# The second attention's operand preparation read straight from PSUM, its stacks interleaved over the partitions and its parts stored by chunk

### What does this kernel compute?

```python
Q, K, V = heads(x @ Wq), heads(x @ Wk), heads(x @ Wv)      # 16 heads of 8 numbers
r = sinusoid_rel_pos(S, dk)
term1 = einsum('bhqd,bhkd->bhqk', Q, K)
term2 = einsum('bhqd,kd->bhqk', Q, r)
term3 = einsum('hd,bhkd->bhk', u, K)[:, :, None, :]
term4 = einsum('hd,kd->hk', v, r)[None, :, None, :]
scores = (term1 + term3 + rel_shift(term2 + term4)) / sqrt(dk)
out = (softmax(scores) @ V) @ Wo + bo
```

### What was edited?

- ScalarE no longer copies raw projections out. VectorE reads them in PSUM, adds the bias and multiplies by the sine or cosine table in one instruction, adds in PSUM, and subtracts from there; the projections of odd and even chunks have four banks each.
- GpSimd no longer turns; it makes all four low parts of a chunk.
- "Up" is shifted by one token when it is rounded, so that every stack is read at whole sequences.
- The term for a row's next query and key is a product of the projections already there, summed over a head's rows by a small matmul. TensorE's projections of queries and keys by token are gone.
- Parts are stored as [chunk, kind, part, row, 512 tokens]. A stack's rows are interleaved: each transfer fills 16 rows, six partitions apart. There are 15 reads for each sequence (13 before) and 3 for the constant rows (1 before).
- Both of the first two stacks are read out of chunk 0. The second takes the place of the parts of chunks 0 and 1, so it waits for chunk 1's stores. Each store is issued when its kind is done.
- The arena lies right behind buffers whose sizes put it at a multiple of 64 bytes, and grows to hold the position rows; these are made during the mixture before.

```diff
-    for c in (2 * par, 2 * par + 1):
-        store_parts(c)
-    for c in (2 * par, 2 * par + 1):
-        sp.wait_ge(b_parts[c].sem, b_parts[c].moved(N_STORE))
...
-    load_stacks(par, par)
+stack_constants(0)
+store_parts(0)
+sp.wait_ge(b_parts[0].sem, b_parts[0].moved(N_STORE))
+load_stacks(0, 0)
+store_parts(1)
+sp.wait_ge(b_parts[1].sem, b_parts[1].moved(N_STORE))
+stack_constants(1)
+load_stacks(0, 1)
+for c in range(2, NC):
+    store_parts(c)
+for c in range(2, NC):
+    sp.wait_ge(b_parts[c].sem, b_parts[c].moved(N_STORE))
```

```diff
+def rows_of(stack, pair):
+    return stack[pair:STK:2 * len(PAIRS)]
...
+for pair, (q, k) in enumerate(PAIRS):
+    load(rows_of(flat(kst[par]), pair), two(key_parts[one], k), b_stack[par])
+    for dst in (qlo, qup):
+        load(rows_of(flat(dst[par]), pair), two(query_parts[one, 0], q), b_stack[par])
+    for k_, dst in ((1, qlo), (2, qup)):
+        load(rows_of(flat(dst[par]), len(PAIRS) + pair), two(query_parts[one, k_], q), b_stack[par])
```

VectorE, for each chunk (GpSimd's two products, one sum and one subtraction of the turned query are gone):

```diff
+turn_by(PS[:, low_], other, 4, C_SIN1).then_inc(b_sin.sem, 1)
+turn_by(PS[:, other], other, 4, C_SIN2).then_inc(b_sin.sem, 1)
...
+turn_by(rest[:, 0], query, 3, C_COS1).then_inc(b_cos.sem, 1)
+turn_by(rest[:, 1], query, 3, C_COS2).then_inc(b_cos.sem, 1)
+for j, bank in enumerate((low_, other)):
+    nc.vector.tensor_tensor(PS[:, bank], rest[:, j], PS[:, bank], ALU.add).then_inc(b_turned.sem, 1)
...
+nc.vector.scalar_tensor_tensor(out=prods[...], in0=PS[:, query]..., scalar=column(2), in1=keyf[...], op0=ALU.add, op1=ALU.mult)
+nc.vector.scalar_tensor_tensor(out=rest[:, CONTENT], in0=PS[:, query], scalar=column(2), in1=part(c, CONTENT, 0), ...)
+nc.vector.tensor_tensor(rest[:, KEY], PS[:, key], part(c, KEY, 0), ALU.subtract)
+nc.vector.tensor_tensor(rest[:, LOW], PS[:, low_], part(c, LOW, 0), ALU.subtract)
+nc.vector.tensor_tensor(by_seq(rest[:, UP])[:, :, 0:SEQ - 1], by_seq(PS[:, other])[:, :, 1:SEQ], ...)
```

More of the change, by code:

```diff
@@ L35 @@
 SCALE = float(DH) ** -0.5
-RUNS = [3, 2, 1]
-NPROD = sum(RUNS)
+KEY_SLOTS = [1, 1, 0, 0, 2]
+PAIRS = ((1, 0), (1, 2), (0, 3))
+NPROD = 2 * len(PAIRS)
+CONTENT, KEY, LOW, UP = range(4)
 HALF = NPROD * DH
+PLACE = (1, 2, 0)
 STK = 2 * HALF
@@ L56 @@
 C_LAST = C_SLOT + SLOT_TILES * NE
-C_COS1 = C_LAST + NT
+C_SEL = C_LAST + NT
+C_COS1 = C_SEL + H
 C_SIN1, C_COS2, C_SIN2 = C_COS1 + SEQ, C_COS1 + 2 * SEQ, C_COS1 + 3 * SEQ
@@ L63 @@
 W_ALL = W_COL + 5
+ARENA = 28200
 class Signal:
@@ L105, in build_program @@
         xT = sb("xT", [P, TOK + P])
+        spread = sb("spread", [P, 3, NT])
+        mean_var = sb("mean_var", [P, NT, 2])
+        arena = sb("arena", [P, ARENA])
         W = sb("W", [P, W_ALL])
@@ L126, in build_program @@
         msk = sb("msk", [P, 2, HG, P], U8)
[L127 to L130, removed]
+        rowb = sb("rowb", [P, D])
         used = [0]
@@ L162, in build_program @@
         slotf, ecmp, eidf = cut(NT), cut(SLOT_TILES, NE), cut(2, SLOT_TILES)
+        rpos, rpb = cut(2, SEQ)[0:DH], cut(3, SEQ, dt=BF16)[0:DH]
         used[0] = 0
[L165 to L169, removed]
-        pb = cut(NC, 12, CH, dt=BF16)
-        used[0] = after_shared
+        stack_0 = cut(3, H, SEQ, dt=BF16)
+        before_parts = used[0]
+        pb = cut(NC, 12, CH, dt=BF16)
+        vnext, vals = cut(NT, D), cut(NT, D)
+        before_rests = used[0]
+        rests = cut(2, 4, CH)
+        keyf = cut(2, CH + 1)
+        after_rests = used[0]
+        otok, t4 = cut(2, H, 9), cut(2, D)
+        prods = xn[:, :, 0:D]
+        used[0] = before_rests
         prT = cut(2, HG, QT * P)
         vring = cut(2, QT, H * VW)
[L175 to L181, removed]
+        osb = cut(2 * HG, P)
+        assert used[0] <= after_rests
+        pr = xT[:, 0:TOK].rearrange("p (a b t) -> p a b t", a=2, b=HG)
+        used[0] = before_parts
+        stack_1 = cut(3, H, SEQ, dt=BF16)
+        assert used[0] <= before_parts + 2 * 12 * CH // 2
+        stacks = (stack_0, stack_1)
+        kst, qlo, qup = [[stack[:, j] for stack in stacks] for j in range(3)]
         on = xn[:, :, 0:D]
@@ L275, in build_program, with part, chunk_banks @@
         b_on_turn, b_on_col, b_out, b_res = signal("b_on_turn"), signal("b_on_col"), signal("b_out"), signal("b_res")
[L277 to L284, removed]
+        N_STORE = 6
+        N_CONST = 2 + len(PAIRS)
+        N_BATCH = 5 * len(PAIRS)
+        def part(c, t, j):
+            return pb[:, c, 3 * t + PLACE[j]]
+        def chunk_banks(c):
+            first = 4 * ((c + 1) % 2)
+            return range(first, first + 4)
         block = ctx.enter_context(nc.Block())
@@ L308, in _ @@
                 load(w3t[:, e], w3[e].rearrange("(k p) n -> p k n", p=P), ffn_here)
-            load(rowb[:, 0], rows[0:1, :].to_broadcast([P, D]), b_here)
-            load(rowb[:, 1], rows[1:2, :].to_broadcast([P, D]), b_here)
-            load(rpos[:, 0], positions, b_here)
+            load(rowb[:], rows[0:1, :].to_broadcast([P, D]), b_here)
             rows_v = slot_rows.rearrange("(s p) d -> s p d", p=P)
@@ L321, in ffn @@
             def ffn(f):
+                if f == 0:
+                    sp.wait_ge(ln_var[1].sem, ln_var[1].item(NC - 1))
+                    load(rpos[:, 0], positions, pos_here)
                 sp.wait_ge(f_sent[f].sem, f_sent[f].moved(NT))
@@ L351, in _ @@
                 sp.wait_ge(b_pos.sem, b_pos.item(3))
[L352 to L362, removed]
@@ L379, in load_stacks @@
[L379 to L391, removed]
@@ L393, in _ @@
-                for par in range(2):
-                    for c in (2 * par, 2 * par + 1):
-                        store_parts(c)
-                    for c in (2 * par, 2 * par + 1):
-                        sp.wait_ge(b_parts[c].sem, b_parts[c].moved(N_STORE))
[L399 to L405, removed]
-                    load_stacks(par, par)
+                for slot, j in enumerate(KEY_SLOTS):
+                    load(pos_parts[slot], rpb[:, j], b_pos_out)
@@ new lines, in stored @@
+                def stored(of_kind):
+                    return of_kind.rearrange("c p t -> p c t")
+                def store_parts(c):
+                    for k, t in enumerate((CONTENT, KEY, LOW, UP)):
+                        sp.wait_ge(b_low.sem, b_low.item(4 * c + t))
+                        if t == KEY:
+                            for first, count, j in ((0, 2, 1), (2, 2, 0), (4, 1, 2)):
+                                load(stored(key_parts[c, first:first + count]),
+                                     part(c, KEY, j).rearrange("p (a t) -> p a t", a=1).to_broadcast([P, count, CH]),
+                                     b_parts[c])
+                        else:
+                            load(stored(query_parts[c, max(k - 1, 0)]), pb[:, c, 3 * t:3 * t + 3], b_parts[c])
@@ new lines, in rows_of, with stack_constants @@
+                def rows_of(stack, pair):
+                    return stack[pair:STK:2 * len(PAIRS)]
+                def stack_constants(par):
+                    load(qup[par][STK:STK + 1], row96[0:1].rearrange("a (h t) -> a h t", h=H), b_stack[par])
+                    load(kst[par][STK:STK + 1], row96[1:2].rearrange("a (h t) -> a h t", h=H), b_stack[par])
+                    for pair, (_, k) in enumerate(PAIRS):
+                        load(rows_of(kst[par], len(PAIRS) + pair),
+                             pos_parts[k:k + 2].rearrange("c d (a t) -> (c d) a t", a=1).to_broadcast([2 * DH, H, SEQ]),
+                             b_stack[par])
@@ new lines, in load_stacks, with two, flat @@
+                def load_stacks(c, par):
+                    def two(of_kind, first):
+                        return of_kind[:, first:first + 2, :, par * SEQ:(par + 1) * SEQ].rearrange(
+                            "a c (d h) t -> (a c d) h t", d=DH)
+                    def flat(ap):
+                        return ap
+                    one = bass.ds(c, 1)
+                    for pair, (q, k) in enumerate(PAIRS):
[4 more added lines that the diff above has]
+                            load(rows_of(flat(dst[par]), len(PAIRS) + pair), two(query_parts[one, k_], q), b_stack[par])
@@ L663, in attention @@
             def attention():
[L664 to L665 removed]
+                for c in range(2):
+                    turn_tiles(2, c, lambda n: xn[:, n, 0:D])
+                pe.wait_ge(f_res[0].sem, f_res[0].item(NC - 1))
                 pe.wait_ge(pad_set.sem, pad_set.item(0))
[L667 to L672, removed]
[L673 to L686 removed]
@@ L687, in attention, with project_chunk @@
-                pe.wait_ge(b_tokd.sem, b_tokd.item(2 * (NT // 4) - 1))
-                pe.wait_ge(b_tokv.sem, b_tokv.item(2 * (NT // 4) - 1))
+                def project_chunk(c):
+                    pe.wait_ge(ln_cols[2].sem, ln_cols[2].item(0 if c == 0 else NC - 1))
+                    if c >= 2:
+                        pe.wait_ge(b_tokv.sem, b_tokv.item(2 * (c - 2) + 1))
+                        pe.wait_ge(b_rest.sem, b_rest.item(4 * (c - 2) + 3))
```

(141 more changed lines are left out.)

167 lines of the change are left out of this document (23 added, 144 removed).

### What did one profiled run look like?

How to read it: one execution, slowest core, us unless ns; L and a number is a source line. 1 busy time by engine, 2 the same in 40 slices (tenths; PEclk the granted TensorE clock), 3 DMA queues, 4 the chain that set the end, 5 groups by cost and what they waited for, 6 DMA issues and landing times.

```text
span 649.6 us, 13502 instructions
## 1 busy us (share of the span) xinstructions
PE 548.9 (84%) x4042; PEld 363.6 (56%) x4043; DVE 407.6 (63%) x1022; ACT 341.0 (52%) x734; POOL 180.7 (28%) x232
## 2 busy tenths in 40 slices
PE   2988568979999968364859999999997797999997
PEld 2322163545666545254748878778875354566654
DVE  4799774623333274995749999999995472333323
ACT  6311076223333355753648999999996622233331
POOL 0377600451222303763002121211111035133220
PEclk9999877999999996786789999999999799899999
DMA  8950000022111080249893754685200001211104
GB/s 296 343 99 0 1 1 1 26 57 35 35 36 30 10 159 9 105 154 209 232 137 68 116 81 79 90 120 82 41 3 1 1 21 60 36 34 32 35 10 131
DMA packets 79846, 48.95 MB, mean 75 GB/s; under 512 B 10980, under 2 KB 76066, under 8 KB 79804
## 3 DMA queue, kind: packets, MB, share of 16 engines
q1 hardware_dynamic: 77312, 44.26, 32.4%
q0 software_dynamic: 2496, 4.22, 1.9%
HBM read 32.17 MB, written 17.20 MB: 76 GB/s over the span
## 4 chain that ended last, share of the span: by engine, by line
PE 55%; DVE 17%; issue 8%; ACT 8%; SPq 6%; DMA 4%; POOL 1%; DVEq 0%; ACTq 0%; POOLq 0%
PE PS L610 8%; PE PS L753 7%; PE PS L590 6%; PE PS L595 6%; SPq L292 6%; PE PS L770 4%; PE PS L518 4%; PE PS L602 3%; ACT xn L1296 3%; PE PS L525 3%; DVE PS L899 3%; DVE arena L908 2%; PE PS L710 2%; PE PS L530 2%; DVE stats L853 1%
## 5 line engine op out<-in xcount | busy, mean ns | idle before, releaser
L1422 ACT ACTIVATE arena<-PS,nmax 128x256 f32<-128x256 f32 x256 | 101.3, 488 | 17.1 <-DVE nmax L1200 15.7
L1497 POOL DMA_INDIRECT token_out<-arena,slot_ids x46 | 45.2, 983 | 129.4 <-DVE arena L1055 129.4
L1196 DVE TENSOR_REDUCE mxs<-PS 128x4 f32<-128x1024 f32 x64 | 78.4, 1224 | 2.2
L1429 ACT COPY arena<-PS 128x512 f32<-128x512 f32 x128 | 70.8, 625 | 9.1 <-PE PS L753 9.1
L753 PE MATMUL PS<-C,arena 128*128 128x128 f32 x512 | 70.3, 281 | 1.1 <-ACT arena L1429 0.9
L1356 ACT COPY arena<-PS 128x512 f32<-128x512 f32 x46 | 27.0, 586 | 79.4 <-PE PS L602 79.4
L610 PEld LDWEIGHTS PS<-w3t,arena 128*128 128x128 f32 x368 | 44.5, 191 | 34.4 <-issue 34.4
L1055 DVE COPY arena<-PS 128x128 f32 (+1 forms) x46 | 13.4, 292 | 79.8 <-PE PS L610 79.8
L753 PEld LDWEIGHTS PS<-C,arena 128*128 128x128 f32 x512 | 56.5, 143 | 5.8 <-ACT arena L1422 1.0
L1193 DVE COPY_PREDICATED PS<-msk,PS 128x512 f32<-128x512 uint8 x64 | 44.1, 690 | 19.5 <-PE PS L729 8.9
L610 PE MATMUL PS<-w3t,arena 128*128 x368 | 52.6, 286 | 3.2 <-ACT arena L1356 3.2
(11 more groups left out here) (155 smaller groups left out, 1057.8 us busy)
## 6 DMA issues: line engine op xcount, KB each, us to landing
arena<-query_parts SPq DMA_DIRECT2D x32, 192.0 KB
query_parts<-arena SPq DMA_DIRECT2D x12, 384.0 KB, 3.9
w<-w_dram SPq DMA_DIRECT2D x2, 2048.0 KB, 14.3
arena<-query_parts SPq DMA_DIRECT2D x32, 128.0 KB
arena<-key_parts SPq DMA_DIRECT2D x8, 384.0 KB
slot_rows<-crow SPq DMA_DIRECT2D x2, 1483.5 KB, 12.1
arena<-slot_rows SPq DMA_DIRECT2D x46, 64.5 KB, 1.9
w3t<-w_dram SPq DMA_DIRECT2D x8, 256.0 KB, 6.4
```

The source lines that it names most:

```text
L1196: nc.vector.tensor_reduce(mxs[:, k % 2], main, AX_X, ALU.max).then_inc(s_max.sem, 1)
L1422: nc.scalar.activation(pr[:, k % 2, a], main[:, a], ACT.Exp, scale=SCALE, bias=nmax[:, (k // HG) % 2, h:h + 1]).then_inc(s_exp.sem, 1)
L1429: nc.scalar.copy(prT[:, k % 2, 2 * a:2 * a + 2].rearrange("p a t -> p (a t)"), PS[:, 5 + a])\
L1497: pool.indirect_dma_start(token_out[:, :], bass.IndirectOffsetOnAxis(ap=slot_ids[:, s:s + 1], axis=0), er[:, s], None, bounds_check=TOK - ...
```

### How long did it take before?

| what | value |
|---|---|
| time, median of 3 | 649.74 us (647.46 to 650.24) |
| the profiled execution's own time | 651.45 us |
| its span in the trace | 649.6 us |
| busy: TensorE matmul, VectorE, ScalarE, GpSimd | 548.9, 407.6, 341.0, 180.7 us |
| mean granted TensorE clock | 0.931 |
| attention b: first projection starts (L672) | 249.11 us |
| VectorE starts on chunk 0 (L1152) | 252.63 us |
| last subtraction of chunk 3 (L1166) ends | 298.95 us |
| first scores (L729) | 307.72 us |
| first scores of the second sequence (L729) | 339.83 us |
| last weight transposes of the attention (L753) start | 491.54 us |
| queue of SyncE: packets, share of 16 engines | 77312, 32.4% |

### What was expected?

The prediction took VectorE's chain over four chunks, then SyncE's queue, as the bound where the change acts. Its terms, 20 + 10 - 6 = 24 us less, gave 626 us, with 616 to 638 us holding it 8 times in 10.

### Did it help?

The edit saved 5.5% of the run time.

The kernel with the change takes 614.41 us (median of 4, 613.98 to 615.19) against 649.65 us for the kernel before in the same comparison: a ratio of 0.945, 95% interval 0.9425 to 0.9475, faster by 35.2 us. That is outside the range that was given, on the fast side by 1.6 us. In the traces the span goes from 649.6 to 611.8 us.

The account below looks back on a forecast made before the run.

Parts of the forecast that it names:

- VectorE's chain and then SyncE's queue bound the preparation: Before the first scores: VectorE's four chunks, about 11.5 us each, bind first, then SyncE's queue of stores and stack reads.
- The rows that the forecast compared: VectorE's f32 operations in the preparation: 1088 to 1694 ns on the arena beside GpSimd, 687 ns for the one reading PSUM.
- The pace of a chunk, 8.3 us: VectorE's preparation after the change: eleven operations a chunk at 0.69 us, 7.6 us, with waits about 8.3 us.
- The start of the chain: VectorE's four chunks, 252.63 to 298.95 us before, were to end near 285 us; no earlier start was named.
- First scores near 288 us, held by the first stack: Stack 0 needs chunk 0 alone, fifteen reads until 278 us, landed by 286; first scores 20 us earlier than 307.72.
- The second wait goes: Second sequence: stack 1 waits for chunk 1 only, ready near 306 us before sequence 0 ends at 309; saves some 10 us.
- Six microseconds given back: Losses: 3 us for the third stack landing near 330 to 334 us, 3 us for GpSimd's late padding of the values.
- cheaper transfers lie off the critical path: Reads of whole, aligned 512 B pieces may shorten the landings, but off the critical path in the loop; no gain counted.
- The sum: Whole kernel: 20 us for first scores plus 10 for the second wait minus 6 given back, 24 us less, 626 us.

### Why was the prediction wrong on the size and right on the cause?

The main cause of the 35.2 us is the shorter chain of VectorE in the second attention's preparation. It ends 24.3 us earlier (298.95 to 274.70 us): 18.6 of them come from a faster pace over its four chunks (46.3 us for the four before, 27.8 after) and 5.7 from an earlier start. With idle work on VectorE that puts its end back to 301.65 us, 27.0 later, the first scores come 27.0 us later too, and the changed kernel gives back 25.6 us (640.04 us). The rest, 11 to 14 us, is what the other parts of the change are worth at the old pace: that slowed kernel, whose chain ends 2.7 us later than before, is still 10.8 us faster than the kernel before. Among these parts are the new order of stores and reads and the spreading of the stacks' rows over the partitions, which take the waits for the stacks away. Spreading alone gave the kernel before 7.8 us; the order was not tried alone in it.

- **That VectorE's chain and then SyncE's queue bound the preparation: right.** In the kernel before, GpSimd's operations cut to 8 or 16 columns took VectorE's from 1088 and 1694 ns to 688 and 686 ns, and the kernel gained 12.6 us, stopped there by 9.7 us of waiting for the first stack. The rows that the forecast compared did not prove it: the operations that read PSUM, at 687 ns, ran while GpSimd stood still. One instruction compared with itself does: 1.57 us beside GpSimd, 0.68 us without it. The Trainium skill, SBUF — State Buffer, section "SBUF: two separate sides", says that VectorE and GpSimd share a pair of SBUF ports, which a VectorE instruction with two SBUF inputs needs when GpSimd reads SBUF, and that the loser is blocked for the whole instruction. The trace agrees on which instructions suffer: only operations with two inputs in the arena or the tables were long, and in the changed kernel, where each has at least one input in PSUM, none passes 0.75 us on average beside sixteen GpSimd operations of 1155 ns.
- **The pace of a chunk, 8.3 us: this term was mis-sized.** I took 11 x 0.69 us, and added waits. It measured 6.94 us (the four chunks' first sums start at 249.50, 256.44, then 263.38 and 270.31 us), because an instruction of 0.68 us is followed by the next one after 0.60, and no wait of another engine came in between once the chunks ran. Over four chunks that is 5.4 us.
- **The start of the chain: a change put at nothing without a reason.** I counted the four chunks from the old start, 252.63 us, and so came near 285. Counted back from its end at the measured pace, the chain starts at 246.9 us, 5.7 earlier. TensorE's first projection starts at 241.91 us instead of 248.10, as chunk 0 is projected before the tokens of chunks 2 and 3 are transposed, and no copy out of PSUM stands ahead of VectorE. No run undoes this alone. Pace and start together end the chain at 274.70 us.
- **First scores near 288 us, held by the first stack: the wrong holder.** They start at 279.70 us, 8.3 sooner than I had said, behind the value projections (3.8 us) and their copy. I had expected the stack's reads to be issued until 278 us; they were issued from 260.39 to 270.1, and nothing waited for them. I had left out the 5.0 us that pass between VectorE's last subtraction and the first scores; with them my own chain would have given 290 us, so this omission hid 2 us of the error. With the old order of stores and reads alone put back the first scores do wait 5.1 us for the stack and start at 287.10 us.
- **The second wait goes: right.** From the first scores to the last transposes the attention takes 174.85 us instead of 183.82, 9.0 less; I had said 10.
- **Six microseconds given back: did not come.** I had set 3 us for a late third stack and 3 us for GpSimd's padding of the values. The third stack's reads were issued from 303.39 to 315.4 us, before the second sequence's scores were done at about 322, and GpSimd had padded the values by 281.3 us. TensorE was busy for all 30 us from 300 to 330.
- **That cheaper transfers lie off the critical path: wrong as a judgement of their worth.** I wrote them off because nothing waits for them in the loop. With each 16-row read put back on adjacent partitions alone, the kernel took 629.47 us, 15.1 more, nearly all of it behind the first scores: a store of query parts took 7.1 us to land instead of 3.6 by the median, and the second and third sequences waited 3.3 and 6.9 us. With spread rows alone the kernel before gained 7.8 us. They are off the path only because they are cheap.
- **The sum.** Predicted 20 + 10 - 6 = 24 us; in the trace 28.0 + 9.0 = 37.0: 8 us more ahead of the first scores, 1 less behind them, and the 6 us that were not given back. The medians show 35.2 us, and the forecast of 626 us was 11.6 us too high. The parts do not add up singly: undone one at a time, the order costs 8.8 us, the spreading 15.1 and the early end of VectorE's chain 25.6, together 49.5. That is more than the whole gain: delays that run beside each other count once when all are there.

Not settled: how VectorE's 24.3 us divide among the end of the contention, the fewer steps and the earlier start. Ending the contention alone, in the kernel before, moved its last subtraction from 298.95 to 283.15 us, 15.8 of them. Read from the timelines, the remaining 8.5 are some 5.4 of earlier start and 3.1 of fewer steps in the chain; no run isolates either, nor the share of reading PSUM directly. One operand moved back to SBUF could not show it, as that operation ran beside GpSimd for 0.1 us at most.

### What carries over to other kernels?

Where VectorE and GpSimd prepare the same data, look for one VectorE instruction with two SBUF inputs that runs now beside GpSimd and now without it. If it is long only beside it (1.57 against 0.68 us here), read the matmul's output in PSUM and give GpSimd less. A comparison with other operations proves little if those ran while GpSimd stood still. When a small read fills only some partitions, spread them over the whole range: the matmul's row order is free if both operands share it. When a chain is made shorter, ask also when it can start. And price a transfer that nothing waits for by what it displaces: look at the DMA share for the bytes moved, above all where stores and reads run together.

### What did the runs show of the hardware?

- The same traffic costs the DMA engines very different time by the partitions that one transfer fills. From 360 to 400 us, reads of 16 adjacent partitions: share 0.93 at 98 GB/s. The 8- to 48-row reads on adjacent partitions of the kernel before: 0.65 at 99 GB/s. 16 rows six apart: 0.34 at 98 GB/s. 24, 16 and 8 rows four apart: 0.32 at 87 GB/s. Divided by the share these are 105, 152, 288 and 272 GB/s, which compares prices and is no ceiling, as the share adds up packets' times and can pass 1. Measured directly, reads of 16 adjacent partitions queued one behind the other moved 116 GB/s from 320 to 330 us, at a share of 1.22. The Trainium skill, SBUF — State Buffer, section "Door 1: The DMA port swizzle", says that the partition number decides the port, that partitions 0 to 15 reach four of the sixteen, and gives 104 GB/s for them. The 116 GB/s measured here are near it but above it; these reads filled six different groups of 16 partitions in turn, and whether that explains the difference no run shows.
- The bytes came in at 87 to 99 GB/s in the loop in all of these, so mainly the share told of the price. It cost time first where stores were queued with reads: a store of 384 KB took 7.1 us to land by the median instead of 3.6.
- Both engines of the contention are slowed. In the kernel before, a VectorE operation of 0.68 us took 1.57 beside GpSimd, and a GpSimd product of 1.09 us (at 272.65 us, beside a VectorE reduction with one input in SBUF) took 1.59 at 252.69 us.
- VectorE's f32 operations of 512 columns with an input in PSUM are shown as 0.68 us long and start 0.60 us apart, so a chain of them is priced by the distance and not by the length.
- Around a wait of 6.9 us that ended at 337 us the granted clock of the stretch from 330 to 345 us was 0.66, against 1.00 without the wait. TensorE's 79 matmuls there took 102 ns each, against 71 ns for the 208 of the changed kernel in the same stretch (a mean over different shapes). So part of the 15.1 us of that run, of which 10.3 are waiting and 0.7 a later first score, is slower matmuls.
